# Stationary operands of 64 columns split into two of 32, in two column groups of TensorE

**Trace summary.** The page is one execution under the profiler, slowest core; times in us unless marked ns, Lnnn a source line. Parts: engine busy times, 40 slices in busy tenths (PEclk is TensorE's granted clock), DMA queues, the critical chain, the costliest instruction groups (busy, mean ns, idle before and its releaser), DMA issues. The chain is left out here.

```text
span 1400.7 us, 28408 instructions
## 1 busy us (share of the span) xinstructions
PE 1127.8 (81%) x11114; PEld 546.2 (39%) x11138; DVE 899.6 (64%) x1736; ACT 647.2 (46%) x1229; POOL 247.3 (18%) x371
## 2 busy tenths in 40 slices
PE   4888888888888877789777678888888867789776
PEld 2512222222222225575356422333333324575355
DVE  7488788788788425360885687677777525360784
ACT  1106666666666754450531004455655633550532
POOL 5301416416200020002000421222220020002000
PEclk9659999999999998999897857799999989999887
DMA  7100000000000002300000360000000001300001
GB/s 151 31 0 1 9 1 9 8 0 8 1 0 0 1 0 53 72 1 1 0 2 2 107 74 1 9 9 9 9 6 7 10 12 43 81 2 1 1 2 32
DMA packets 95160, 26.85 MB, mean 19 GB/s; under 512 B 68736, under 2 KB 94336, under 8 KB 94656
## 3 DMA queue, kind: packets, MB, share of 16 engines
q1 hardware_dynamic: 93728, 24.79, 9.0%
q10 hardware_dynamic: 1312, 0.43, 0.2%
HBM read 9.48 MB, written 5.24 MB: 11 GB/s over the span
## 5 line engine op out<-in xcount | busy, mean ns | idle before, releaser
L773 ACT ACTIVATE probs<-score 128x512 f32<-128x512 f32 (+3 forms) x896 | 436.4, 553 | 349.5 <-PE score L621 216.6
L803 DVE TENSOR_REDUCE mx<-unit 128x1 f32<-128x1024 f32 x256 | 301.1, 1219 | 35.0 <-PE unit L685 34.5
L685 PE MATMUL unit<-kt,qt_max 56*128 56x512 bf16 (+3 forms) x896 | 252.1, 394 | 67.1 <-DVE mx L803 29.0
L621 PE MATMUL score<-qt,kt 56*128 56x512 bf16 (+3 forms) x896 | 271.6, 370 | 29.1 <-ACT probs L773 23.8
L648 PE MATMUL weighted<-probs,v_aug 128*32 128x512 f32 (+3 forms) x1792 | 227.2, 579 | 11.0 <-ACT ysum L763 7.1
L799 DVE CUSTOM_DVE_ANT_0 masked<-unit,late 128x128 bf16<-128x128 f32 (+7 forms) x256 | 183.7, 755 | 42.1 <-PE unit L685 39.7
L685 PEld LDWEIGHTS unit<-kt,qt_max 56*128 56x128 bf16 x896 | 54.1, 96 | 288.5 <-DVE mx L803 127.5
L621 PEld LDWEIGHTS score<-qt,kt 56*128 56x128 bf16 x896 | 71.2, 94 | 144.2 <-ACT probs L773 108.5
L1276 ACT ACTIVATE diag<-bank 32x512 f32<-32x512 f32 (+1 forms) x96 | 56.8, 592 | 74.7 <-PE bank L1092 68.1
L152 PE MATMUL bank<-A_up_hm,identb 128*128 128x512 bf16 x260 | 67.4, 408 | 20.2 <-PEq L456 10.7
L1251 DVE TENSOR_TENSOR fb<-bank,weight 64x256 f32<-64x256 f32 x128 | 77.3, 604 | 7.6 <-PE bank L961 5.5
(11 more groups left out here) (183 smaller groups left out, 1446.9 us busy)
## 6 DMA issues: line engine op xcount, KB each, us to landing
fa<-hid SPq DMA_DIRECT2D x64, 128.0 KB, 2.9
scratch_qkv<-rows SPq DMA_DIRECT2D x8, 384.0 KB, 4.0
qkv<-scratch_qkv SPq DMA_DIRECT2D x32, 96.0 KB, 3.2
x<-in_L_attn_a_x SPq DMA_DIRECT2D x4, 256.0 KB, 6.4
wd<-in_L_ffn_W_down SPq DMA_DIRECT2D x1, 1024.0 KB, 13.6
router_dn<-router_dn SPq DMA_DIRECT2D x1, 1024.0 KB, 7.0
scratch_y<-y SPq DMA_DIRECT2D x8, 128.0 KB, 4.5
yrows<-scratch_y SPq DMA_DIRECT2D x8, 128.0 KB, 2.1
```

The lines of the kernel that those rows point to most:

```text
L621: ins = nc.tensor.matmul(score[u % 3][:, off:BANK], kt[par][rows, g // 2, kb * P:kb * P + P], qt[par][rows, g // 2, qh * BANK + off:(qh + ...
L685: ins = nc.tensor.matmul(ubuf[:, h:end], qt_max[rows, pair, t * P:t * P + P], kt[par_prep][rows, pair, h:end], start=True, stop=True)
L773: nc.scalar.activation(probs[:, u % NP, off:BANK], score[u % 3][:, off:BANK], ACT.Exp, scale=scale).then_inc(probs_ready, 1)
L803: nc.vector.reduce_max(mx[:, pair, t, g:g + 1], ubuf[:, 0:width], AXX).then_inc(unit_done, 1)
```

**Timings so far.**

- median of three runs: 1394.07 us (1387.65 to 1409.57)
- the profiled execution: 1402.45 us, span 1400.7 us
- granted TensorE clock, mean: 0.907
- TensorE multiply busy: 1127.8 us (81%), 11114 instructions
- TensorE weight load busy: 546.2 us (39%)
- VectorE, ScalarE, GpSimd busy: 899.6, 647.2, 247.3 us

**Computes.**

```python
def kmoe(x_flat, W_router, A, B, scale, bias, d_in1, d_in2, d_out1, d_out2, top_k):
    logits = x_flat @ W_router.T
    vals, idx = jax.lax.top_k(logits, top_k)          # top 2 of 64 experts
    probs = jax.nn.softmax(vals, axis=-1)
    xs = x_flat.reshape(-1, d_in1, d_in2)
    Ag = A[idx]
    Bg = B[idx]
    Y = jnp.einsum('nkoi,nij,nkpj->nkop', Ag, xs, Bg)
    out = jnp.einsum('nkop,nk->nop', Y, probs).reshape(-1, d_out1 * d_out2)
    return out * scale + bias

x_flat = x.reshape(-1, 32 * 32)                       # 256 tokens of 1024
h = kmoe(x_flat, W_up, A_up, B_up, scale_up, bias_up, 32, 32, 64, 64, 2)
h = gelu(h, approximate=False)
y = kmoe(h, W_down, A_down, B_down, scale_down, bias_down, 64, 64, 32, 32, 2)
```

**Change tried.** Each product with a stationary operand of 64 columns, in four places, becomes two products with 32 of the columns each, which write to neighbouring groups of 32 PSUM partitions and stream the same moving operand. The arithmetic of each output element and the waits are the same.

```diff
--- before.py
+++ after.py
@@ -312,8 +312,10 @@
                             pe.wait_ge(by_act, CHUNKS + j - 3)
                         wd_by_p = wd[:].rearrange("e (o p) -> e p o", p=F1)
                         for p in range(8):
-                            ins = nc.tensor.matmul(b[0:64, p * 64:(p + 1) * 64], wd_by_p[:, 8 * (j - 1) + p, :],
-                                                   self.ident[0:64, 0:64], start=True, stop=True)
+                            for c in range(2):
+                                ins = nc.tensor.matmul(b[32 * c:32 * c + 32, p * 64:(p + 1) * 64],
+                                                       wd_by_p[:, 8 * (j - 1) + p, 32 * c:32 * c + 32],
+                                                       self.ident[0:64, 0:64], start=True, stop=True)
                     else:
                         pe.wait_ge(by_act, CHUNKS + j - 3)
                         for g in range(4):
@@ -1004,8 +1006,10 @@
                         for r in range(TOKROWS):
                             for half in range(2):
                                 v = xt[:, 8 * half:8 * half + 8, :].rearrange("c t (n r) -> c (t n) r", r=TOKROWS)
-                                ins = nc.tensor.matmul(b[64 * half:64 * half + 64, 0:P], self.router_up[:, r, :],
-                                                       v[:, :, r], start=r == 0, stop=r == TOKROWS - 1)
+                                for c in range(2):
+                                    at = 64 * half + 32 * c
+                                    ins = nc.tensor.matmul(b[at:at + 32, 0:P], self.router_up[:, r, 32 * c:32 * c + 32],
+                                                           v[:, :, r], start=r == 0, stop=r == TOKROWS - 1)
                     elif kind == "logits":
                         spare = bank_free(pe, ("route", 1))
                         keep_clock(spare, BUSY["gelu"])
@@ -1015,8 +1019,10 @@
                                 keep_clock(spare, BUSY["logits"])
                             for half in range(2):
                                 rows = slice(64 * half, 64 * half + 64)
-                                ins = nc.tensor.matmul(b[rows, 0:P], self.router_dn[rows, p, :], hid[rows, :, p],
-                                                       start=p == 0, stop=p == F1 - 1)
+                                for c in range(2):
+                                    at = 64 * half + 32 * c
+                                    ins = nc.tensor.matmul(b[at:at + 32, 0:P], self.router_dn[rows, p, 32 * c:32 * c + 32],
+                                                           hid[rows, :, p], start=p == 0, stop=p == F1 - 1)
                     elif kind == "route":
                         emptied(pe, ("logits", job[1]))
                         ins = nc.tensor.transpose(b[:, 0:P], logit_t[:], self.ident[:])
@@ -1089,8 +1095,11 @@
                         for x in range(4):
                             for d in range(2):
                                 m = 8 * j + 2 * x + d
-                                ins = nc.tensor.matmul(b[64 * d:64 * d + 64, x * P:(x + 1) * P], hid[:, 64 * h + m, :],
-                                                       fa[:, m * P:(m + 1) * P], start=True, stop=True)
+                                for c in range(2):
+                                    at = 64 * d + 32 * c
+                                    ins = nc.tensor.matmul(b[at:at + 32, x * P:(x + 1) * P],
+                                                           hid[:, 64 * h + m, 32 * c:32 * c + 32],
+                                                           fa[:, m * P:(m + 1) * P], start=True, stop=True)
                         ins.then_inc(filled, 1)
                         if j:
```

**Forecast.** TensorE was taken to bound the kernel wherever the change acts. From 1394 us, 3 us for the down steps' ends and 2 us for the transposes came off, with the logits unchanged: 1389 us, range 1372 to 1408.

**After the run.** The edit cost 0.87% of the run time.

| | before | after |
|---|---|---|
| median of 20 runs | 1398.51 us | 1405.91 us |
| lowest to highest | 1387.65 to 1414.60 | 1398.29 to 1428.52 |
| span of the profiled execution | 1400.7 us | 1413.3 us |
| granted TensorE clock, mean | 0.907 | 0.909 |
| TensorE multiply instructions | 11114 | 12322 |

The ratio is 1.0087, with a 95% interval of 1.0057 to 1.0117: the kernel became about 12 us slower (8 to 16). All ratios here leave out the runs that fell in a slower state of the chip, while the medians in the text are of all runs, so a ratio and the quotient of two medians needn't agree.

A forecast was written before the change was run, and what follows sets the result against it.

The forecast's parts named there:

- That TensorE is what the kernel waits for where the change acts: Everywhere the change touches: TensorE is the limit, so a real saving there would reach the kernel's end; no separate size.
- That a split doubles the streaming and only pays for itself if the overlap doubles, and that 64-column operands overlap already: Split products: twice the instructions need twice the overlap; 64-column operands already overlap, so the first down step stays about 41.9 us.
- That the split logits stay at 3.7 us a group: Down router's logits: four column groups give 64 instructions in about 3.7 us, as 32 took 3.68 us before.
- The way in which it could be slower, four stepped streams that can't be read at the old rate: Down router's logits: 1024 instructions at 115 ns, 118 us instead of 59, kernel about 1450 us; slower by over 2%: 0.11.
- The transposes, 2 us won: Router transposes: if weight load limits their one column group, two groups win up to half of 14.4 us; 2 counted.
- That the ends of the two down steps overlap more once they share a shape, 3 us won: First and second down step: one shared shape may let the ends between them overlap, 0.1 us on 32 steps, 3 us.

**Why the prediction was wrong.**

Forecast were 1389 us (1372 to 1408), 5 us faster than before. The median of 1405.91 us lies inside that range, but only because the range is wide: the kernel became about 12 us slower.

**The main cause.** The kernel became 0.87% slower because the down router's logits, on which everything waits, went from 59.2 to 76.7 us. With those logits alone split, the kernel before became 1.20% slower (1413.47 against 1395.97 us); with those logits alone put back, the changed kernel was level with the one before (0.9986, 0.9941 to 1.0032) and the logits took 59.2 us again. They slow down because of how their moving operand is read: 128 elements 256 bytes apart. Kernels that differ only in this read show it: with neighbouring elements, or with elements 32 or 252 bytes apart, the split logits took 1.95, 3.90 and 3.87 us for a group of 64 instructions (eight slices), with 256 bytes 4.77 us. Per instruction (time of a group less the last instruction's duration, by the count less one) the paces are:

| moving operand of the logits | 64 columns, 32 instructions | 32 columns, 64 instructions |
|---|---|---|
| neighbouring elements | (1.96 - 0.27) / 31 = 55 ns | (1.95 - 0.27) / 63 = 27 ns |
| 32 bytes apart | not tried | (3.90 - 0.41) / 63 = 55 ns |
| 252 bytes apart | not tried | (3.87 - 0.41) / 63 = 55 ns |
| 256 bytes apart (the kernel's) | (3.68 - 0.39) / 31 = 106 ns | (4.77 - 0.47) / 63 = 68 ns |

A split is free when the pace of one instruction halves: 55 to 27 with a plain read, and what 106 would need is 53, which steps of 32 and 252 bytes all but reach (the whole form at these two steps was not run). At 256 bytes it only falls to 68 ns, and twice 68 less 106 is 30 ns on each of 512 instructions, 15 us; the rest of the 17.5 us is the longer last instruction of each group.

**That TensorE is what the kernel waits for where the change acts: right for the logits and the transposes.** The 17.5 us lost in the logits and the 4.6 us won in the transposes came out as 12.6 us between the two profiles. For the first router and the down steps, whose times hardly changed, no run shows it.

**That a split doubles the streaming and only pays for itself if the overlap doubles, and that 64-column operands overlap already: right.** The first down step took 39.9 to 41.9 us in three profiles with whole operands and 41.0 to 42.5 in five with split ones; with a plain read the logits took 31.9 us whole and 31.6 split.
**That the split logits stay at 3.7 us a group, as four column groups would carry twice the instructions in the same time: this is the step that failed.** It measured 4.77 us, 17.5 us over both rounds on a term that was put at zero. The evidence for it was the first router, where two streams already read the same partitions at a like pace, with a step between elements. But that router's elements lie 32 bytes apart, the down router's 256. The first router did stay the same when split (3.94 us for 64 after 3.96 for 32), and the down router's logits, read 32 bytes apart, took 3.90. A pace was carried from one step to another, and the step was what mattered.

**The way in which it could be slower, four stepped streams that can't be read at the old rate: the right mechanism at the wrong size.** It was priced as if the two further column groups brought no overlap at all (115 ns for each of 1024 instructions, 59 us more). The measured average is 4.77 / 64 = 75 ns, where 57 would have cost nothing: most of the further overlap came.

**The transposes, 2 us won: right in sign, and between 0.6 and 4.6 by the clock.** Whole, they took 14.4 to 14.5 us in three profiles, at a mean granted clock of 0.50 to 0.61. Split, they took 9.8 us in three profiles, at 1.00, and 13.9 us in two, at 0.50. Windows of before, then of the split kernel at 9.8 us, then of the kernel with the logits put back, at 13.9 us (length, busy PE, PEld, DVE, ACT, POOL, clock, DMA):

```profile
41.00:43.00 2.00, 2.00 (x21) 1.93 (x19) 0.10 (x1) 0.60 (x1) 0.00 (x0) 1.00 0.00 0
...
45.00:47.00 2.00, 2.00 (x21) 2.00 (x19) 0.00 (x0) 0.82 (x2) 0.00 (x0) 0.50 0.00 0
```

```profile
41.00:43.00 2.00, 2.00 (x60) 2.00 (x58) 0.15 (x1) 0.72 (x2) 0.20 (x2) 1.00 0.03 8
...
45.00:47.00 2.00, 2.00 (x60) 2.00 (x58) 0.00 (x0) 0.96 (x2) 0.00 (x0) 1.00 0.04 8
```

```profile
41.00:43.00 2.00, 2.00 (x44) 2.00 (x41) 0.00 (x0) 0.82 (x2) 0.00 (x0) 0.50 0.00 0
...
45.00:47.00 2.00, 2.00 (x42) 2.00 (x40) 0.00 (x0) 0.70 (x2) 0.00 (x0) 0.50 0.00 0
```

In the whole form 21 instructions run in 2 us both at the full clock (1.00, 2.4 GHz) and at half of it (0.50, 1.2 GHz): 14.44 us over 128 instructions, 113 ns each, is a pace that TensorE's clock doesn't set. Weight loads fill that stretch (14.28 of 14.40 us), so they are the likely limit, but no run isolates them. In the split form 60 run in 2 us at the full clock and 42 to 44 at half. That the transposes kept the full clock in the profile after, and so won 4.6 us there, was no part of the forecast, and whether the split has to do with it is open.

**That the ends of the two down steps overlap more once they share a shape, 3 us won: not to be told from zero.** From the copy of the last logits to the end of the kernel the three profiles with the whole down step took 103.5, 102.6 and 102.1 us, the five with the split one 101.8, 102.3, 101.6, 103.0 and 101.9.

The sum so failed by one term above all, the logits: 17.5 us put at zero. What stays open is why 256 bytes is bad, whether other steps, such as 128 or 512 bytes, are, and whether it takes two streams from the same partitions or four in all; no run changed only that.

**What to carry to other kernels.**

Before splitting a stationary operand to use more column groups, look whether the wider ones overlap already: compare the time of a run of instructions with their count and their duration. If they do, the split is twice the instructions at twice the overlap, and has little to win; here it won only where a single group of 64 columns was at work, in the transposes. A pace that is read from a neighbouring row holds only for the same access pattern: count the step of the moving operand as part of the shape, and where more streams are to read with a step, time a neighbouring step too: here 252 bytes in place of 256 was 0.9 us per 64 instructions faster.

**What the runs showed of the hardware.**

A stepped moving operand is costly even without any split: 32 instructions that read 256 bytes apart take 3.68 us, with neighbouring elements 1.96 us, and one lasts 390 ns in place of 269. The Trainium skill's "Advanced Engine Details and Errata", section "SBUF Cachelines", says that SBUF has lines of 16 bytes and that an access to a different line each time pays a penalty; these rows agree, as the split form goes at 27 ns an instruction with neighbouring elements and at 55 or more with steps of 32, 252 and 256 bytes. No step under 32 bytes was tried, so the length of a line isn't shown. A step of 256 bytes costs the split form a further 23% over one of 252 (4.77 against 3.87 us).

At half the clock the split transposes ran at 13.88 / 256 = 54 ns for an instruction, at the full clock at 9.84 / 256 = 38 ns; the same instructions so differ by 4 us from one profile to another. Whole, they went at 113 ns at either clock.
